# One transformer block with linear attention and a mixture of experts: modulation products moved behind the first projections, and the work between attention and experts reordered, with the tails cleared from three queues

## The edit

The modulation products for the gates and for the second layer norm run behind the q product of tile 0 instead of before the first step, and VectorE's work on them goes to the head of the gate steps in step 1; ScalarE's wait for the second set of columns goes to the step that uses them, and TensorE's wait for the gated output weights to the first output projection. At the seam, only the first of the two up products stands before the last tile's rank product, and the other stands between that and the product that completes the counts. VectorE takes the counts before its shared work, makes the whole table behind one shared product, and copies it out behind the next; TensorE's table product is one shared product earlier. Of the 32 tails GpSimd clears 8, ScalarE 12 (four between its first two gates, eight behind the second) and SyncE 12.

```diff
--- before.py
+++ after.py
@@ -298,7 +298,7 @@
         flat = ps[:, :, :].rearrange("p b n -> p (b n)")
 
 
-        names = """c_in wmod_first_in wmod_in w_in wo_in wg_in shared_in experts_in tails_in nobody_in const_a const_done
+        names = """c_in wmod_first_in wmod_in w_in wo_in wg_in shared_in experts_in tails_in act_tails_in nobody_in const_a const_done
             tanh_done silu_twice silu_done wide_done modcol_mm modcol_done row_mods_mm gate_steps modrow_done
             wTps_done wT_done wo_done
             ln1_stats_d ln1_mv_d ln1_var_d ln1_rstd_d n1_d nT_d hT_d q_d kv_d q_max_d q_off_d kx_d v_d q_exp_d
@@ -327,7 +327,7 @@
         pairs_of = pair_rows.rearrange("(t k) d -> t (k d)", k=TOPK)
         x_parts = (0, 2, 12, 22, NT)
         GROUPS = NT // 4
-        TAILS = E // 2
+        POOL_TAILS, ACT_TAILS = 8, 12
         EARLY = 2
 
         def ge_all(eng, *waits):
@@ -428,14 +428,15 @@
 
 
             sp.wait_ge(s["tail_i_d"], 1)
-            with sp.Fori(TAILS // 4, E // 4) as i:
+            with sp.Fori((POOL_TAILS + ACT_TAILS) // 4, E // 4) as i:
                 clear_tails(sp, Table(sp, tail_i, E * REGION - P), Count(sp, i, 4, 0, {}), s["nobody_in"])
 
 
             for p in range(2):
                 sp.wait_ge(scattered[p], 16 * TOPK * NT // 2)
-            sp.wait_ge(s["tails_in"], 16 * TAILS)
-            sp.wait_ge(s["nobody_in"], 16 * (1 + E - TAILS))
+            sp.wait_ge(s["tails_in"], 16 * POOL_TAILS)
+            sp.wait_ge(s["act_tails_in"], 16 * ACT_TAILS)
+            sp.wait_ge(s["nobody_in"], 16 * (1 + E - POOL_TAILS - ACT_TAILS))
             sp.wait_ge(s["table_d"], 3)
 
             first_rows = Table(sp, row_i, ROWS - P)
@@ -540,7 +541,7 @@
 
 
             gp.wait_ge(s["tail_i_d"], 1)
-            with gp.Fori(0, TAILS // 4) as i:
+            with gp.Fori(0, POOL_TAILS // 4) as i:
                 clear_tails(gp, Table(gp, tail_i, E * REGION - P), Count(gp, i, 4, 0, {}), s["tails_in"])
 
             def scatter(b0, b1, b2, b3, b4, r):
@@ -597,23 +598,25 @@
                         mm = pe.matmul(ps[:, A_BANK + 2 * b + h, 0:D], c_wide[:, j, b, :],
                                        wmod_sb[:, j, chunk * D:(chunk + 1) * D], start=(j == 0), stop=(j == KD - 1))
                     mm.then_inc(s["row_mods_mm"], 1)
-            pe.wait_ge(s["wmod_in"], 16)
-            pe.wait_ge(s["wide_done"], 1)
-            for b in range(B):
-                modulation_rows(b)
+            def all_modulation_rows():
+                pe.wait_ge(s["wmod_in"], 16)
+                pe.wait_ge(s["wide_done"], 1)
+                for b in range(B):
+                    modulation_rows(b)
+                for i in range(2):
+                    for o in range(KD):
+                        for j in range(KD):
+                            at = (3 + i) * D + P * o
+                            mm = pe.matmul(ps[:, S_BANK, 4 * i + 2 * o:4 * i + 2 * o + 2], wmod_sb[:, j, at:at + P], c_silu[:, j, :],
+                                           start=(j == 0), stop=(j == KD - 1))
+                mm.then_inc(s["modcol2_mm"], 1)
+
             pe.wait_ge(s["wT_done"], 1)
-            for i in range(2):
-                for o in range(KD):
-                    for j in range(KD):
-                        at = (3 + i) * D + P * o
-                        mm = pe.matmul(ps[:, S_BANK, 4 * i + 2 * o:4 * i + 2 * o + 2], wmod_sb[:, j, at:at + P], c_silu[:, j, :],
-                                       start=(j == 0), stop=(j == KD - 1))
-            mm.then_inc(s["modcol2_mm"], 1)
 
             def scores(t1):
 
                 if isinstance(t1.n, int) and t1.n == 0:
-                    pe.wait_ge(s["wo_done"], 1)
+                    pe.wait_ge(s["sums_clear"], 1)
                     pe.wait_ge(s["wg_in"], 16)
                 ge(pe, s["qT_d"], t1.n + 1)
                 for r in range(PAIRS):
@@ -648,11 +651,11 @@
                                    skip_group_check=True)
                 return mm
 
-            def shared_up(g, p, turn, hc, part=early):
+            def shared_up(g, p, turn, hc, part=early, products=range(2)):
                 rows = part[0]
                 ge(pe, h2g_in[p], 16 * turn)
                 ge(pe, s["act_s_d"], 2 * g + (hc - 1))
-                for m, wsb, done in ((0, ws1_sb, "g_mm"), (2, ws3_sb, "u_mm")):
+                for m, wsb, done in [((0, ws1_sb, "g_mm"), (2, ws3_sb, "u_mm"))[i] for i in products]:
                     for j in range(KD):
                         mm = pe.matmul(ps[:, m + hc, :], wsb[:, j, hc * P:(hc + 1) * P], rows[:, p, :, j, :],
                                        start=(j == 0), stop=(j == KD - 1))
@@ -695,6 +698,8 @@
                 if t3:
                     if t1:
                         ge(pe, s["q_off_d"], t1.n + 1)
+                    if isinstance(t3.n, int) and t3.n == 0:
+                        pe.wait_ge(s["wo_done"], 1)
                     ge(pe, s["y_out"], t3.n + 1)
                     for j in range(KD):
                         mm = pe.matmul(ps[:, Y_BANK, 256:256 + D], yT[:, j, :], wo[:, t3.b, j, :],
@@ -710,6 +715,8 @@
                 if t5:
                     ge(pe, s["chosen_d"], t5.n + 1)
                     to_rank(t5, before_bf).then_inc(s["rank_mm"], 1)
+                    if isinstance(t5.n, int) and t5.n == NT - 1:
+                        shared_up(0, 0, 1, 0, early, [1])
                 if t0:
                     ge(pe, s["hT_d"], t0.n + 1)
                     for j in range(KD):
@@ -720,6 +727,8 @@
                     for j in range(KD):
                         mm = pe.matmul(ps[:, Y_BANK, 0:D], hT[:, j, :], wT[:, j, 0:D], start=(j == 0), stop=(j == KD - 1))
                     mm.then_inc(s["q_d"], 1)
+                    if isinstance(t0.n, int) and t0.n == 0:
+                        all_modulation_rows()
                 if t1:
                     if t2:
                         ge(pe, s["att_raw"], 2 * t2.n + 2)
@@ -755,7 +764,7 @@
             def first_up():
                 pe.wait_ge(s["shared_in"], 48)
                 pe.wait_ge(s["row_d"], NT)
-                shared_up(0, 0, 1, 0)
+                shared_up(0, 0, 1, 0, early, [0])
             over_tiles(pe, step, {NT + 5: first_up})
             shared_up(0, 0, 1, 1)
 
@@ -763,13 +772,13 @@
                 shared_up(g, g % 2, g // 2 + 1, 0)
                 pe.wait_ge(s["ws2_gated_d"], 2 * B)
                 shared_down(g - 1)
-                shared_up(g, g % 2, g // 2 + 1, 1)
             pe.wait_ge(s["wide_d"], 4)
             for h in range(2):
                 for m in range(2):
                     mm = pe.matmul(ps[:, 6, (2 * m + h) * P:(2 * m + h + 1) * P], wide[:, h, m, :], ident[:, :],
                                    start=True, stop=True)
             mm.then_inc(s["table_mm"], 1)
+            shared_up(EARLY - 1, (EARLY - 1) % 2, (EARLY - 1) // 2 + 1, 1)
             shared_down(EARLY - 1)
             pe.wait_ge(s["table_d"], 3)
             pe.wait_ge(s["act_s_d"], KD * EARLY)
@@ -848,6 +857,8 @@
                         .then_inc(s["v_d"], 1)
                 if t4:
                     ge(act, s["n2T_mm"], t4.n + 1)
+                    if isinstance(t4.n, int) and t4.n == 0:
+                        act.wait_ge(s["modcol2_d"], 1)
                     ge(act, s["rowT_mm"], t4.n - 1)
                     ge(act, h2T_kept[t4.p], 16 * t4.pair)
                     for j in range(KD):
@@ -910,10 +921,15 @@
                     ge(act, s["q_off_d"], t0.n + 1)
                     ge(act, s["q_soft_d"], t0.n)
                     act.activation(q_exp[:, :], q_off[:, :], ACT.Exp, scale=SCALE).then_inc(s["q_exp_d"], 1)
-            act.wait_ge(s["modcol2_d"], 1)
             over_tiles(act, step)
+            def clear_four(first, end):
+                with act.Fori(first // 4, end // 4) as i:
+                    clear_tails(act, Table(act, tail_i, E * REGION - P), Count(act, i, 4, 0, {}), s["act_tails_in"])
             shared_gate(0, 0)
+            act.wait_ge(s["tail_i_d"], 1)
+            clear_four(POOL_TAILS, POOL_TAILS + 4)
             shared_gate(0, 1)
+            clear_four(POOL_TAILS + 4, POOL_TAILS + ACT_TAILS)
             with act.Fori(1, EARLY) as i:
                 regs = {}
                 for hc in range(KD):
@@ -966,19 +982,19 @@
             steps = s["gate_steps"]
             mod_rows, size = ps[:, A_BANK:A_BANK + 2 * B, 0:D], g_size[:, :, :]
             gate_rows = modrow[:, :, :, :].rearrange("p b i d -> p (b i) d")
-            dve.wait_ge(s["row_mods_mm"], 2 * B)
-            dve.tensor_scalar(gate_rows, mod_rows, 0.0, 0.5, ALU.is_ge, ALU.subtract).then_inc(steps, 1)
-            dve.wait_ge(steps, 1)
-            dve.tensor_tensor(size, gate_rows, mod_rows, ALU.mult).then_inc(steps, 1)
-            dve.wait_ge(s["modcol2_mm"], 1)
-            dve.tensor_copy(modcol2[:, 0, :, :], ps[:, S_BANK, 0:4].rearrange("p (j b) -> p j b", j=KD))
```

(24 more changed lines are left out.)

## The computation

```python
mod = (silu(c) @ wmod).reshape(2, 6, 1, 256)
sa, ca, ga, sb, cb, gb = (mod[:, i] for i in range(6))
ga = (2 * (ga >= 0) - 1) * maximum(abs(ga), 0.25)      # gb the same
h = layernorm(x) * (1 + ca) + sa
x = x + ga * attn(h)
h = layernorm(x) * (1 + cb) + sb
x = x + gb * ffn(h)

# attn: q, k, v = split(h @ w.T); k_exp = exp(k * scale) + 1e-6
#   qs = softmax(q * scale) / cumsum(k_exp)
#   y_t = qs_t @ sum over s <= t of (k_exp_s outer v_s), then y @ w_out
# ffn: the 4 best of softmax(h @ Wg) per token; expert e takes its tokens in order,
#   at most 2048: (silu(h @ W1[e]) * (h @ W3[e])) @ W2[e], times the token's weight;
#   plus the shared expert (silu(h @ Ws1) * (h @ Ws3)) @ Ws2
```

## Baseline

| what | before |
|---|---|
| time, median of 3 runs | 750.81 us (749.87 to 751.68) |
| the profiled execution | 750.16 us, span 748.5 us |
| TensorE busy | 681.6 us, 91% of the span |
| VectorE busy | 494.9 us, 66% |
| ScalarE busy | 447.8 us, 60% |
| GpSimd busy | 389.9 us, 52% |
| chain of waits, 325 to 405 us: SyncE issuing clears (L364) | 8.2% |
| the same: clears landing (slots<-no_row) | 5.2% |
| page, slices of 18.7 us: the two fullest DMA slices behind the seam | 316 and 325 GB/s |
| timeline: gate steps of VectorE, L970, L972, L983, L986, L991 | 1.22, 1.22, 1.22, 0.69, 1.43 us |
| timeline: modulation columns on TensorE, L609; clearing of the bank on VectorE, L978 | 1.84 us; 0.48 us |
| chain of waits: first clear of SyncE's second and third group of four | 374.30 and 377.91 us |
| the same: first product of the experts (L800) | 392.05 us |

### One profiled run, no edit

One profiled execution on the slowest core, in us unless ns is written; L12 is line 12 of the kernel. 1 busy time (PEld: TensorE's weight loads), 2 busy tenths in 40 slices (PEclk: granted clock), 3 DMA queues, 4 the chain that ended last, 5 costly groups with the idle time before them and its releaser, 6 DMA issues.

```text
span 748.5 us, 19824 instructions
## 1 busy us (share of the span) xinstructions
PE 681.6 (91%) x4772; PEld 513.6 (69%) x4773; DVE 494.9 (66%) x2297; ACT 447.8 (60%) x1140; POOL 389.9 (52%) x468
## 2 busy tenths in 40 slices
PE   6699999999999999993859999999999999979990
PEld 6357777777777777762437888888888788835550
DVE  1578888888888888862345565666656566537784
ACT  1268888888888888862205666766676666610100
POOL 3001555556555555554533565656565556547666
PEclk9699999999999999996889999999999999989996
DMA  9996222222222222232375554555555455349984
GB/s 289 312 295 210 77 75 74 74 74 75 76 76 75 76 74 74 74 116 82 110 219 158 153 157 147 161 156 158 162 156 159 141 163 158 97 175 316 325 278 141
DMA packets 73834, 111.61 MB, mean 149 GB/s; under 512 B 11447, under 2 KB 56380, under 8 KB 73793
## 3 DMA queue, kind: packets, MB, share of 16 engines
q1 hardware_dynamic: 57088, 72.15, 32.1%
q0 software_dynamic: 14592, 36.87, 13.6%
q10 hardware_dynamic: 2112, 2.10, 0.9%
HBM read 63.47 MB, written 51.78 MB: 154 GB/s over the span
## 4 chain that ended last, share of the span: by engine, by line
PE 82%; DMA 5%; issue 4%; DVE 2%; SPq 2%; POOL 2%; ACT 1%; POOLq 0%; DVEq 0%; ACTq 0%
PE ps L785 18%; PE ps L807 9%; PE ps L716 8%; PE ps L657 6%; PE ps L626 4%; PE ps L800 4%; PE ps L640 4%; PE ps L721 4%; PE ps L620 4%; PE ps L700 3%; PE ps L676 2%; PE ps L667 2%; PE ps L794 2%; PE ps L634 2%; PE ps L684 2%
## 5 line engine op out<-in xcount | busy, mean ns | idle before, releaser
L551 POOL DMA_INDIRECT pair_rows<-work,dest x160 | 157.6, 985 | 120.8 <-issue 94.7
L785 PE MATMUL ps<-w,work 128*128 x640 | 165.9, 382 | 0.8 <-ACT work L929 0.3
L528 POOL DMA_INDIRECT slots<-row,slot_i x128 | 126.0, 984 | 62.9 <-issue 54.7
L785 PEld LDWEIGHTS ps<-w,work 128*128 128x128 f32 x640 | 121.7, 191 | 19.2 <-issue 2.9
L807 PE MATMUL ps<-w2e,work 128*128 x320 | 96.0, 382 | 0.7 <-DVE work L1227 0.5
L1227 DVE COPY work<-ps 128x128 f32<-128x128 f32 x160 | 46.8, 293 | 74.8 <-PE ps L794 73.1
L936 ACT ACTIVATE work<-ps,wt 128x256 f32<-128x256 f32 x160 | 75.9, 474 | 14.6 <-PE ps L807 2.4
L926 ACT ACTIVATE work<-ps 128x128 f32<-128x128 f32 x160 | 44.4, 278 | 63.7 <-PE ps L785 63.7
L929 ACT COPY work<-ps 128x256 f32<-128x256 f32 x160 | 59.6, 373 | 25.0 <-PE ps L800 17.1
L832 ACT ACTIVATE work<-ps 128x1024 f32<-128x1024 f32 x64 | 65.5, 1023 | 11.0 <-PE ps L626 10.8
L800 PE MATMUL ps<-ident,work 128*128 128x128 f32 x320 | 61.9, 276 | 8.2 <-DMA work<-slots 8.2
(11 more groups left out here) (178 smaller groups left out, 1405.6 us busy)
## 6 DMA issues: line engine op xcount, KB each, us to landing
work<-slots SPq DMA_DIRECT2D x160, 136.0 KB
w<-pair_rows SPq DMA_DIRECT2D x32, 512.0 KB, 4.7
w2e<-in_L_ffn_W_dram SPq DMA_DIRECT2D x1, 4096.0 KB, 22.4
h2T_dram<-work SPq DMA_DIRECT2D x32, 128.0 KB, 1.7
out_dram<-w SPq DMA_DIRECT2D x32, 128.0 KB, 3.6
x_all<-in_L_attn_x_dram SPq DMA_DIRECT2D x3, 1280.0 KB, 12.9
pair_rows<-work,dest POOLq DMA_INDIRECT x160
slots<-no_row SPq DMA_DIRECT2D x17, 136.0 KB, 3.2
```

The source lines that it names most:

```text
L528: gp.indirect_dma_start(slots, bass.IndirectOffsetOnAxis(ap=slot_i[:, t5.p, k:k + 1], axis=0), row[:, t5.p, :], None).then_inc(scattered[t ...
L551: gp.indirect_dma_start(pair_rows, bass.IndirectOffsetOnAxis(ap=dest[:, q, :], axis=0), yb[:, q % 4, :], None, bounds_check=N * TOPK - 1, ...
L785: mm = pe.matmul(ps[:, 2 + q % 2, 0:2 * HE], xbT[:, q, j, :], w13[:, ds(e, 1), j, :].rearrange("p o n -> p (o n)"), start=(j == 0), stop=( ...
```

## On the chip

The kernel now needs 0.76% less time.

The changed kernel took 744.29 us (median of 3 runs, 743.59 to 745.73) against 750.81 us; the ratio is 0.9924 with a 95% interval of 0.9899 to 0.9949. The profiled execution took 744.29 us, its span is 742.7 us.

The account below looks back on a forecast made before the run. At the seam no engine was taken to be full; the expert blocks wait for the cleared tails. Landing, low clock and start summed as 750.8 - 5.5 - 0.6 + 0.7 = 745.4 us, range 742.0 to 748.4.

Parts of the forecast that it names:

- The early release: Seam between attention and experts: counts taken directly behind the last rank product, so the cast ends near 365.0 us, 4.1 earlier.
- The clears' landing: Seam: last clear lands near 382 us instead of 387.7, 5.5 us gained; the data alone need about 14 us.
- SyncE's issuing: Seam: SyncE issues twelve clears instead of sixteen, 3.5 us less, not all of it gained.
- The low clock ahead of the experts: Before the experts: a shorter idle of TensorE may give back up to 1 us of low clock; 0.6 us counted.
- The table: Seam: the table comes near 380 us, since the gate in front of it stands behind ScalarE's twelve clears.
- The start: Tile 0, moved modulation products and VectorE's gate work: between 0.3 us gained and 1.7 lost, taken as 0.7 lost.
- The feared way to slower: Seam: ScalarE's clears cost 2 us each, the gate holds the table until 390.5, time 755 us; slower given 0.05.

## Afterwards

### Why the prediction came out right, and where its terms did not

The main cause of the 0.7 to 0.8% by which the kernel became faster (744.29 us, where 745.4 was forecast and 750.81 stood before) is at the seam between attention and experts. It has two parts, each of which needs more than one of the edits. The clears of the 32 tails were released 4.0 us earlier (365.19 instead of 369.15 us), which, with some of them moved off GpSimd and SyncE, brought their last landing 3.4 us forward, from 387.68 to 384.32 (2.9 us in a second profiled execution). And TensorE, which before went idle for 7.6 us ahead of the experts, now had a shared product there and began them at its full clock: from SyncE's first load of expert rows to GpSimd's fifth scatter of their results it took 17.66 us instead of 19.31. With two clearing queues instead of three, useless products that keep TensorE busy there took the kernel from 749.17 to 746.89 us: the warm start alone brought 2.3 us in the medians, 1.3 of them between that load and that scatter.

- **The early release: right.** The prediction had the cast at 365.0 because the counts are taken ahead of the shared work; it ended at 365.19. By itself this is worth little: with the early counts and the old split of 16 and 16 the kernel took 749.17 us against 750.36. GpSimd is held by its scatters until 370 us, and TensorE meets the experts cold.
- **The clears' landing: the direction right, the size wrong.** It was put at 382, from a rate of 325 GB/s, the fullest slice of another stage. The changed kernel moves 294 to 299 GB/s here with the DMA engines busy 0.99 to 1.01 of the time, and the last tiles' scatters share them until 370. The landing came at 384.32, so this term was 3.4 us and not 5.5. The prediction also said that no engine is full at this seam; in the kernel before the DMA engines were 0.95 and 0.96 busy from 375 to 385 us, and TensorE was busy all the time from 365 to 375. With 1.11 MB of further clears the stretch from the release of the clears to their last landing grew from 19.1 to 23.4 us, which shows that the moving and not the issuing sets it.
- **SyncE's issuing: the size wrong.** Four clears fewer were to save 3.5 us of issuing, of which the prediction itself did not count all. Sixteen took 14.01 us and twelve took 13.29: single issues of 0.34 us became up to 1.24 us, where the kernel before had 0.33 to 0.68.
- **The low clock ahead of the experts: sign right, too small.** The prediction allowed up to 1 us and counted 0.6. The trace has 1.65 us between the first load and the fifth scatter. It also named the wrong means: not so much a shorter wait, but a shared product that ScalarE's clears push back until it ends at 387.9 us, just ahead of the first block. (Its 4.4 us from the landing to the first expert product in the kernel before end at 392.05, where the chain of waits enters the experts; TensorE began on the first block at 390.78, 3.1 us behind the landing.) The Trainium skill's page "TensorE: Matmul & The Clock Gate", section "Part 1: The HAM clock gate (the "warmup" mystery)", gives 1.2 GHz as TensorE's default and idle state and 2.4 GHz as the busy one; this trace agrees, with 2.07 us for the first product with expert weights behind an idle time and 1.13 us behind work.
- **The near hit of the sum is in part luck.** The landing was taken 2.1 us too large and the clock 1.05 too small; 0.7 us of loss at the start did not show, and the span has 0.8 us from behind the experts that nobody forecast. So 5.4 us forecast in all stand beside 5.8 in the trace and 6.5 in the medians.
- **The table: its place right, its time 2 us off.** It was expected near 380 behind ScalarE's held-up gate of the shared expert and was done at 382.04, still 2.3 us before the last landing. So the hold on the gate cost nothing here; had the clears landed at 382 as forecast, the table would have been the last thing waited for.
- **The start: no effect as far as runs can tell.** 0.7 us lost was forecast, the middle of a range whose own terms (modulation products from 18 to 20 us on, 4.38 us of them, then 6.8 us of gate work) add up to 29.2 to 31.2 us for the q maximum and not to 28.8 to 30.8. It came at 30.86 us instead of 29.09, but with the modulation put back it stood at 30.27, and that kernel took 744.17 us, 0.9920 of the kernel before, where the changed one took 0.9924 and 0.9927. A loss of 0.7 us lies within the noise of that comparison.
- **The feared way to slower exists, in the other order.** The prediction named ScalarE's clears, at 2 us each, holding back the gate and so the table until 390.5. They cost 1.1 to 1.2 us each, and the gate came at 379.73. With the three queues but the old order of counts and table the kernel took 752.39 us against 750.36: the gate came at 385.04 us and the table at 392.38. In the changed kernel the table is computed before the shared product that waits for this gate, only its copying out stands behind, and the clears are released 4 us earlier.

### What to carry to other kernels

Ask what a third issuing queue can fill: here it helped only before the DMA engines were busy all the time, and it held whatever stood behind it on its engine, so move the dependent steps ahead of it first. Before a stage bound by TensorE, look at what TensorE does in the wait in front of it; a piece of real work at the end of the wait was worth 1.65 us here, half as much as the earlier landing, and it cost nothing because it filled a wait. Take a rate for a transfer from a stretch with the same kind of transfers, not from the fullest slice of the page.

### What the runs showed that was not expected

ScalarE's issue of four clears took 2.40 us at first (366.18) and of the next eight 9.49 us; in the kernel with the third queue and the old order twelve took 13.67 us. With three queues and the DMA engines full, issuing itself slows to 1.1 to 1.2 us a clear, and the engine is held for that long: the next gate of ScalarE came 10.4 us behind the one before it in the changed kernel and 17.5 in the other. GpSimd did not slow down: its eight clears were issued in 4.34 us in the same stretch, 0.54 us each.

The release moved from one execution to the next. In the six profiled executions with early counts it stood between 364.33 and 367.33 us, the later the lower the clock granted to TensorE from 360 to 365 us was: 0.91 for the earliest, 0.50 for the latest. So a landing or a scatter of a single execution can be half a microsecond or more off. Executions of one kernel differed by up to 3.9 us (the kernel before over 18, the one with early counts and two queues over ten), those of the changed kernel by 2.1 us over three and 1.0 over four; how much of this comes from that clock is open.
